# Row-maximum units in three PSUM banks, causal mask added by TensorE, constant shift in the stacks, value products between the two score passes

### What is the reference?

```python
xn = layernorm(x)
# first branch, s: 16 heads of 8, causal, over all 2048 tokens
q, k, v = xn @ Wq.T, xn @ Wk.T * 8 ** -0.5, xn @ Wv.T
s = layernorm(softmax(mask(q @ k.T)) @ v) * gamma + beta;  s = s @ Wo.T
# second branch, f ("FFN"): rmsnorm, rotary q and k with a norm for each head,
# 16 query heads on 4 key heads, causal attention, a sigmoid gate, @ Wo,
# then a top-1 router over 8 experts (hidden size 256)
result = x + s * silu(f)
```

### Which lines change?

1. Units use three banks, 4, 5 and 7, always the one whose last use is oldest (`oldest()` in `bank_uses`). Bank 7 is still used by turns and works.
2. The causal mask of the 256 diagonal units comes from TensorE: after the unit's 4 matmuls, 4 more of N = 128 add a triangle of -1e30 (`MASK`, 64 rows, loaded from DRAM into `EXTRA` and cast to bf16 by GpSimd at step 22). VectorE reads every unit with the plain reduction. The mask of the custom instruction leaves the constants, the new one comes as an input of its own.
3. The FFN shift is placed in the two more rows of `QA` by `constant_shift(b)`, 4 DMAs for a buffer from a row `SHB` that two small VectorE instructions build. FFN scores use 58 rows, and the exponentials have no bias operand. `ones` and `constant_shift` for buffers 0 and 1 stand at the start of SP's order; the third follows the load of slot 5.
4. The order of a step is scores(n, 0), part 0, values, turn, part 1, scores(n, 1), part 2, works. VectorE's order follows.

```diff
@@ -233,6 +233,10 @@
 def bank_uses():
 
     out = []
+
+    def oldest():
+        return min((4, 5, 7), key=lambda bank: max(i for i, use in enumerate(out) if use[1] == bank))
+
     ring = [4, 5, 7, 0, 1, 2, 3]
     for i, w in enumerate(PROLOGUE):
         out.append((w, ring[i % 7], "A" if w[0] == "X" else "D"))
@@ -244,12 +248,12 @@
         if n == LAG:
             out.append((("values", 0), 6, None))
         parts = maxima_at(n)
-        for u in (*parts[0], *parts[1]):
-            out.append((("unit", unit_number(u)), 4 + unit_number(u) % 2, "M"))
+        for u in parts[0]:
+            out.append((("unit", unit_number(u)), oldest(), "M"))
         if ended(n - LAG - 1) is not None:
             out.append((("turn", ended(n - LAG - 1)), 7, "D"))
-        for u in parts[2]:
-            out.append((("unit", unit_number(u)), 4 + unit_number(u) % 2, "M"))
+        for u in (*parts[1], *parts[2]):
+            out.append((("unit", unit_number(u)), oldest(), "M"))
         for name, k in works(n):
             if name == "M":
                 if k < NT:
@@ -289,11 +293,13 @@
 C_LN1, C_GAMMA, C_BETA, C_LN2, C_BG, C_QN, C_KN = range(7)
 L_WA, L_WO, L_WG, L_BO, L_WR, L_BR = 0, 512, 640, 768, 896, 904
 NL = 912
-K_ID, K_TRI, K_CM, K_EARLIER, K_BEFORE, K_RANK, K_TOK, K_SPARE, K_TILE, K_J = 0, 128, 256, 768, 904, 968, 976, 992, 1015, 1038
-NK = 1054
-
-
-def build(nc, x, front, late, const, W12, out):
+K_ID, K_TRI, K_EARLIER, K_BEFORE, K_RANK, K_TOK, K_SPARE, K_TILE, K_J = 0, 128, 256, 392, 456, 464, 480, 503, 526
+NK = 542
+M_EYE = BPC * P
+NMASK = M_EYE + STRIP
+
+
+def build(nc, x, front, late, const, masks, W12, out):
     with ExitStack() as ctx:
         def sb(name, shape, dt=F32):
             return ctx.enter_context(nc.sbuf_tensor(name, shape, dt))
@@ -542,11 +554,24 @@
             for c in range(1, NC):
                 sp.dma_start(XN[:, 4 * c:4 * c + 4, :], xv[:, 4 * c:4 * c + 4, :]).then_inc(s_x[c], 16)
             sp.dma_start(LAT[:, :], late).then_inc(s_lc, 16)
+            sp.dma_start(EXTRA[:, 0:NMASK], masks).then_inc(s_ml, 16)
 
             def ones(b):
                 for e in range(2):
                     sp.dma_start(KA[64 * e + STACK:64 * e + ROWS, b, :, :, :].rearrange("p c h (t s) -> p (c h t) s", s=P),
                                  ONEB[:, :].unsqueeze(1).broadcast_to([2, NC * PAIRS * BPC, P])).then_inc(s_one, 16)
+
+            def constant_shift(b):
+                for row in (STACK, STACK + 1, 64 + STACK, 64 + STACK + 1):
+                    sp.dma_start(QA[row:row + 1, b, :, :, :].rearrange("p c h (t s) -> p (c h t) s", s=P),
+                                 SHB[:, row % 2, :].unsqueeze(1).broadcast_to([1, NC * PAIRS * BPC, P])).then_inc(s_cs, 16)
+
+            sp.wait_ge(s_1b, 1)
+            for b in range(NBUF):
+                ones(b)
+            sp.wait_ge(s_cb2, 1)
+            constant_shift(0)
+            constant_shift(1)
 
             def store_ffn(c):
                 sp.wait_ge(s_lo, 2 * c + 1)
@@ -570,9 +595,6 @@
                 sp.wait_ge(s_wk[c % 2], 16 * PARTS * (c // 2 + 1))
                 for slot in range(2):
                     load(sp, slot, c, (0,) if c == 0 else (0, 1))
-            sp.wait_ge(s_1b, 1)
-            for b in range(NBUF):
-                ones(b)
             for c in range(NC):
                 store_first(c, 0)
                 store_first(c, 1)
@@ -598,6 +620,8 @@
                     sp.wait_ge(s_sc, 2 * (at(k - NBUF, NS - 1) + 1))
                     for c in range(NC):
                         load(sp, k, c, (0, 1))
+                    if k == FFN_SLOT:
+                        constant_shift(k % NBUF)
                 if name == "shift":
                     shift(k)
                 if name == "zeros":
@@ -753,6 +777,9 @@
                 if n == 12:
                     gp.wait_ge(s_nrm, 1)
                     gp.tensor_tensor(SC[:, 1:2], SC[:, 0:1], MHALF[:, 0:1], ALU.pow).then_inc(s_pw, 1)
+                if n == 22:
+                    gp.wait_ge(s_ml, 16)
+                    gp.tensor_copy(MASK[:, :], EXTRA[:, 0:NMASK]).then_inc(s_cm, 1)
                 if n == 20:
                     link(gp.memset(ZERO[:, :], 0.0))
                     gp.sem_inc(s_zz, 1)
@@ -904,8 +931,7 @@
                         if n == 0 and p == 0:
                             act.wait_ge(s_const, 1)
                         w = width(SEQ[n][1])
-                        shift = QKM[:, 0:1] if SLOT_GROUP[SEQ[n][0]] < NKV else 0.0
-                        act.activation(PR[:, (2 * n + p) % RING, :, 0:w], PS[:, 2 * p:2 * p + 2, 0:w], ACT.Exp, bias=shift)\
+                        act.activation(PR[:, (2 * n + p) % RING, :, 0:w], PS[:, 2 * p:2 * p + 2, 0:w], ACT.Exp)\
                            .then_inc(s_ex, 1)
                 if n == at(NG - 1, NS - 1):
                     read(act, ("y", NT - 1))
@@ -970,14 +996,19 @@
                 w = item_width(item)
                 e, pr = UNIT_HALF[hh], UNIT_PAIR[hh]
                 rows = slice(64 * e, 64 * e + STACK)
-                bank = PS[:, 4 + u % 2, :]
+                bank = PS[:, BANK["unit", u], :]
                 if hh == 0 and qb % BPC == 0 and kc == 0:
                     loaded(SLOT_OF[a], c)
                 free(("unit", u))
                 for r in range(0, P, STRIP):
                     q = qb % BPC * P + r
                     last = pe.matmul(bank[r:r + STRIP, 0:w], QA[rows, b, c, pr, q:q + STRIP],
-                                     KA[rows, b, kc, pr, 0:w], start=True, stop=True)
+                                     KA[rows, b, kc, pr, 0:w], start=True, stop=kc < c)
+                if kc == c:
+                    pe.wait_ge(s_cm, 1)
+                    for r in range(0, P, STRIP):
+                        last = pe.matmul(bank[r:r + STRIP, w - P:w], MASK[64 * e:64 * e + 64, M_EYE:M_EYE + STRIP],
+                                         MASK[64 * e:64 * e + 64, r // STRIP * P:(r // STRIP + 1) * P], start=False, stop=True)
                 last.then_inc(s_mm, 1)
                 half[0] = e
 
@@ -996,12 +1027,14 @@
                     pe.wait_ge(s_ex, 2 * (n - 1) + p + 1)
                 if p == 0 and s == FIRST[c]:
                     loaded(slot, c)
-                    if not ffn:
-                        pe.wait_ge(s_one, 32 * NBUF)
+                    pe.wait_ge(s_one, 32 * NBUF)
+                    if ffn:
+                        pe.wait_ge(s_cs, 64 * (2 if slot < FFN_SLOT else 3))
+                    else:
                         before = sum(1 for j in range(slot) if j % NBUF == b and SLOT_GROUP[j] >= NKV)
                         pe.wait_ge(s_sh[b][c], 32 * (before + 1))
                 for e in (1 - half[0], half[0]):
-                    rows = slice(64 * e, 64 * e + (STACK if ffn else ROWS))
+                    rows = slice(64 * e, 64 * e + ROWS)
                     for kb, q0, start in parts:
                         for r in range(0, P, STRIP):
                             key = kb % BPC * P + r
@@ -1148,15 +1181,18 @@
                 work(name, k)
             for n in range(END):
                 parts = maxima_at(n)
-                for p in range(2):
-                    if n < N:
-                        scores(n, p)
-                    for unit in parts[p]:
-                        max_unit(unit)
+                if n < N:
+                    scores(n, 0)
+                for unit in parts[0]:
+                    max_unit(unit)
                 if 0 <= n - LAG < N:
                     values(n - LAG)
                 if ended(n - LAG - 1) is not None:
                     turn(ended(n - LAG - 1))
+                for unit in parts[1]:
+                    max_unit(unit)
+                if n < N:
+                    scores(n, 1)
                 for unit in parts[2]:
                     max_unit(unit)
                 for name, k in works(n):
@@ -1295,6 +1331,9 @@
             link(dve.tensor_tensor(QKM[:, 0:1], QKM[:, 0:1], QKM[:, 1:2], ALU.mult))
             link(dve.tensor_scalar(QKM[:, 1:2], QKM[:, 0:1], -SCALE * HD, BOUND, ALU.mult, ALU.add))
             link(dve.tensor_scalar(QKM[:, 0:1], QKM[:, 1:2], 0.0, None, ALU.min))
+            link(dve.tensor_copy(SHB[:, 0, :], QKM[0:1, 0:1].broadcast_to([1, P])))
+            dve.tensor_tensor(SHB[:, 1, :], QKM[0:1, 0:1].broadcast_to([1, P]), SHB[:, 0, :], ALU.subtract)\
+               .then_inc(s_cb2, 1)
             link(dve.tensor_scalar(HBG, col(C_BG), 0.5, None, ALU.mult))
             link(dve.tensor_scalar(HGAMMA, col(C_GAMMA), 0.5, None, ALU.mult))
             link(dve.tensor_scalar(HBETA, col(C_BETA), 0.5, None, ALU.mult))
@@ -1340,13 +1379,7 @@
                 dve.wait_ge(s_mm, u + 1)
                 w = item_width(item)
                 top = MP[:, BPC * (HG * (qb // BPC) + UNIT_HEAD[hh]) + qb % BPC, kc:kc + 1]
-                bank = PS[:, 4 + u % 2, 0:w]
-                if kc == qb // BPC:
-
```

(27 more changed lines are left out.)

### What did one profiled run look like?

How to read it: one execution, slowest core, us unless ns; L and a number is a source line. 1 busy time by engine, 2 the same in 40 slices (tenths; PEclk the granted TensorE clock), 3 DMA queues, 4 the chain that set the end, 5 groups by cost and what they waited for, 6 DMA issues and landing times.

```text
span 800.7 us, 28924 instructions
## 1 busy us (share of the span) xinstructions
PE 673.8 (84%) x12295; PEld 218.3 (27%) x12295; DVE 548.2 (68%) x1492; ACT 600.1 (75%) x682; POOL 184.6 (23%) x357
## 2 busy tenths in 40 slices
PE   1368877889989899899988888888888988999994
PEld 1122222222222222222222222223232222355542
DVE  6885431777778777676678877777787877545436
ACT  1167977778877788888987787877777687888882
POOL 4363104011012011201120103120032055225241
PEclk9997989999999999999999999999999999999996
DMA  3112224104112000100021001100000050435523
GB/s 117 56 50 61 59 73 150 52 3 78 47 38 63 23 3 6 49 22 2 3 64 33 3 2 48 49 3 2 3 3 2 2 167 27 122 100 172 159 79 89
DMA packets 35852, 41.72 MB, mean 52 GB/s; under 512 B 5916, under 2 KB 26396, under 8 KB 35724
## 3 DMA queue, kind: packets, MB, share of 16 engines
q1 hardware_dynamic: 34052, 36.69, 15.6%
q0 software_dynamic: 1248, 2.57, 1.0%
q10 hardware_dynamic: 424, 0.62, 0.2%
HBM read 29.39 MB, written 10.24 MB: 49 GB/s over the span
## 4 chain that ended last, share of the span: by engine, by line
PE 55%; DVE 19%; ACT 8%; issue 8%; SPq 7%; DMA 2%; POOL 0%; POOLq 0%; ACTq 0%; DVEq 0%
PE PS L1030 25%; PE PS L979 13%; PE PS L1008 8%; ACT PR L908 7%; DVE MP L1349 7%; PE PS L934 6%; DVE PS L1346 4%; SPq L529 2%; SPq L530 2%; PE PS L1040 1%; DMA k_shared<-WORKQ 1%; SPq L532 1%; SPq L533 1%; DVE MP L1346 1%; DVE OT L1370 1%
## 5 line engine op out<-in xcount | busy, mean ns | idle before, releaser
L908 ACT ACTIVATE PR<-PS,QKM 128x1024 f32<-128x1024 f32 (+1 forms) x288 | 287.8, 1068 | 40.3 <-PE PS L1008 39.3
L908 ACT ACTIVATE PR<-PS 128x1024 f32<-128x1024 f32 (+1 forms) x288 | 264.9, 976 | 61.6 <-PE PS L1008 59.5
L1349 DVE TENSOR_REDUCE MP<-PS 128x1 f32<-128x512 f32 x384 | 248.6, 685 | 75.9 <-PE PS L979 73.6
L1030 PE MATMUL PS<-PR,VA 128*18 128x512 f32 (+3 forms) x2560 | 295.0, 543 | 1.2 <-DVE OT L1370 0.6
L1008 PE MATMUL PS<-QA,KA 56*32 56x512 bf16 (+7 forms) x5120 | 237.6, 355 | 31.4 <-ACT PR L908 26.8
L979 PE MATMUL PS<-KA,QA 56*32 56x512 f16 (+3 forms) x2560 | 203.9, 350 | 45.6 <-DVE MP L1349 26.5
L720 POOL TENSOR_SCALAR_AFFINE_SELECT PR<-PR 128x256 f32<-128x256 f32 x256 | 102.3, 417 | 454.7 <-ACT PR L908 452.1
L1346 DVE CUSTOM_DVE_ANT_0 PS<-PS,CON 128x128 f32<-128x128 f32 (+3 forms) x256 | 122.9, 506 | 49.7 <-PE PS L979 46.2
L979 PEld LDWEIGHTS PS<-KA,QA 56*32 56x32 bf16 x2560 | 58.2, 89 | 212.6 <-DVE MP L1349 116.4
L1008 PEld LDWEIGHTS PS<-QA,KA 56*32 56x32 f16 (+1 forms) x5120 | 67.3, 90 | 161.5 <-ACT PR L908 138.5
L1030 PEld LDWEIGHTS PS<-PR,VA 128*18 128x18 f32 x2560 | 46.8, 97 | 94.1 <-issue 87.4
(11 more groups left out here) (178 smaller groups left out, 390.3 us busy)
## 6 DMA issues: line engine op xcount, KB each, us to landing
WORKQ<-in_W SPq DMA_DIRECT2D x16, 450.0 KB, 3.9
QA<-q_parts SPq DMA_DIRECT2D x124, 48.0 KB
WORKK<-in_W SPq DMA_DIRECT2D x7, 450.0 KB, 3.3
KA<-k_parts SPq DMA_DIRECT2D x64, 48.0 KB
q_parts<-WORKQ SPq DMA_DIRECT2D x4, 384.0 KB, 2.9
q_parts<-WORKK SPq DMA_DIRECT2D x4, 384.0 KB, 3.9
expert_tokens<-ZERO SPq DMA_DIRECT2D x1, 1483.5 KB, 10.2
KA<-k_shared SPq DMA_DIRECT2D x60, 24.0 KB
```

The lines of the kernel that those rows point to most:

```text
L908: act.activation(PR[:, (2 * n + p) % RING, :, 0:w], PS[:, 2 * p:2 * p + 2, 0:w], ACT.Exp, bias=shift)\
L1030: last = pe.matmul(PS[STRIP * hh:STRIP * hh + 2 * VW, 6, q0:CH], VA[:, slot % 2, kb, hh, VW * (1 - place):VW * (3 - place)], PR[:, (2 * n ...
L1349: dve.reduce_max(top, bank, AX).then_inc(s_mr, 1)
```

### How fast was the old version?

| | |
|---|---|
| median of 3 runs | 800.93 us (800.92 to 801.12) |
| profiled execution | 802.43 us, span of its instructions 800.7 us |
| busy: TensorE, ScalarE, VectorE, GpSimd | 673.8, 600.1, 548.2, 184.6 us |
| granted TensorE clock, mean | 0.977 |

### What happened to the run time?

New time over old: 0.9626, so faster.

The changed kernel takes 770.39 us (median of 4 runs, 768.59 to 773.58) against 800.92. The ratio is 0.9626, 95% interval 0.9591 to 0.9662. The forecast was 763 us in a range of 742 to 786; the gain is 30.5 us where the sum said 38.1.

The account below looks back on a forecast made before the run. Engines waiting for each other bound the kernel: TensorE behind VectorE's reductions with two unit banks, else the exponentials' double buffer. 47.3 - 6 - 6 - 5 = 30.3, plus 7.8 at the start, 38.1 us: 763 us, 80% range 742 to 786.

Parts of the forecast that it names:

- the two cycle times: Steps before: 2.50 us with three or more units, 2.00 (first branch) or 2.08 (FFN) with two; all 2.09 after.
- Third bank and order, 47.3 us before charges: Steps 34 on: 0.41 us gained per step of three or more units, 0.09 lost per first-branch step of two.
- TensorE's own sum: Steps of three units: TensorE needs 1.9 us, below the 2.09 path; no change claimed once experts fill it in slot 7.
- Bank 7, charged 5 us: 38 works share the bank with units; one in three waits 0.7 us, half on the path: 4, with turns 5.
- rival 1: The wait moves to bank 7 and VectorE, all 38 works wait 0.7 us: 785 us, chance 0.16.
- VectorE, charged 6 us: Slots 2 to 6: VectorE is late next in runs of three-unit steps, 1 us a slot.
- The mask, charged 6 us: 256 diagonal units: mask matmuls cost 0.05 us each group, half on path; rows 8 (overlapping strips) preferred to a serial rate.
- The start, 7.8 us: Up to step 33: both ScalarE waits before casts go, 3.8 us; no bias operand 4, nothing more in later FFN slots.
- The signs: Right: unit waits under 60 us, slots 2 to 4 at 76 to 80, cast waits gone; wrong: work waits beyond 15.
- Rival 4: The third bank does not free TensorE, whose weight load waits for something else: 800 to 806 us, chance 0.03.
- rival 3: Slower: mask matmuls wait until the unit has drained, TensorE becomes the bound: 818 us, chance 0.05.
- rival 2: Masks, VectorE and bank 7 cost nothing, start and slots gain more: 736 us, chance 0.10.

Follow-up runs that it names:

- experiment 1: The changed kernel with the old order of a step (both score passes ahead of the value products): 763.42 us, ratio 0.9537.
- experiment 11: The kernel before with the third bank for units alone (column before+bank): 779.79 us, ratio 0.9716.
- experiment 4: The changed kernel with the FFN shift as bias operand again and the ones written behind the loads of slots 0 and 1: 782.18 us, ratio 0.9757.
- experiment 7: The changed kernel with second- and third-part units kept off bank 7 in steps whose works use it: 758.81 us, ratio 0.9473.
- experiment 6: The changed kernel with each group of four mask matmuls issued twice: 776.16 us, ratio 0.9697.
- experiment 3: The changed kernel with the causal mask of diagonal units added by VectorE's custom instruction again: 768.64 us, ratio 0.9588.
- experiment 12: The changed kernel with units kept off bank 7 before works, old order from step 72, mask by VectorE again: 747.9 us, ratio 0.9334.
- the six programs: The changed kernel and five follow-up kernels with the same code up to step 33; they take 92.1 to 95.5 us there.
- experiment 8: The changed kernel with the FFN shift as bias operand again, the ones still early in SP's order: 776.71 us, ratio 0.9689.
- experiment 2: The changed kernel with units in banks 4 and 5 alone: 795.16 us, ratio 0.9926.

### Why the prediction came out as it did

**What bounds before.** That the second bank's reuse stands in TensorE's way was read rightly: giving the third bank back costs 24.8 us, adding it to the kernel before brings 21. Where it stands was not, and the two cycle times did not describe single steps. From the starts of the exponentials, means in us over the steps from 34 to 256 that have neither a work nor a turn (first the FFN slots, then the first branch):

```
units in a step   before        after         old order     before+bank
two               2.18, 2.08    2.10, 2.00    1.95, 1.88    2.06, 1.88
three             2.28, 2.20    2.12, 2.20    2.09, 2.10    2.17, 2.08
four and more     2.76, 2.72    2.37, 2.32    2.35, 2.28    2.45, 2.23
```

My 2.50 for all with three or more and 2.00 or 2.08 for the rest gave the slots' sums since the errors cancelled (steps with works or turns are longer still), and agreement in three sums did not show it. "A step of two units has no such loop" was wrong: with nothing but the third bank added they get 0.12 to 0.20 us shorter, where I had put nothing. The gain of 0.41 that I gave to every step of three or more is there from four units on (0.39 and 0.40); in steps of three it is 0.16 (0.09 of it the bias operand's, by experiment 4) and 0.00. The order's loss of 0.09 in steps of two is 0.15 and 0.12 (after against the old order), and it is there in steps of three too, 0.03 and 0.10. That the sum came near is in part luck.

**Third bank and order, 47.3 us before charges.** By stretch, expected and found: steps 34 to 71 12.2 and 11.7; slot 2 6.8 and 4.4; slot 3 4.7 and 4.3; slot 4 8.3 and 6.6; slot 5 7.7 and 1.1; slot 6 6.4 and -1.5; slot 7 1.2 and -5.4. The charges took 17 us off without a place, and the first four fit with them, slot 3 by luck: 3.0 of its 4.3 us are the bias operand's (experiment 4), for which I had put nothing there, and some 2 of the 11.7 in steps 34 to 71 as well. The last three are where the sum failed. Of that the granted clock makes 0.9 to 1.6 us in slot 5 and 1.6 in slot 6; two terms explain most of the rest.

**The order in slot 7, and in TensorE's sum, put at nothing.** "After them experts fill TensorE" was right, and the conclusion, no change, was wrong: there every microsecond of TensorE counts, and the order costs it 0.26 us in the step shown, and 5.1 us over steps 260 to 287, 0.18 a step on their mean. The step that failed is TensorE's own sum: it was drawn up for steps with units ("seven half passes of 0.21 us in pairs"), and for these steps not at all. In this stretch no unit stands beside the passes, and with the value products between them they do not overlap (0.34 each against 0.56 for both); the works behind the second pass take 0.14 more. The chain above and experiment 1 show the cost. The Trainium skill ("TensorE: Matmul & The Clock Gate", Step-by-step: what each phase is for) says that a weight load is pulled ahead of running matmuls when its rows of the array do not conflict, or into the background weights. The trace is in keeping with a limit of that kind: the second score pass's first weight load begins 0.98 us after the value products' matmuls began (684.55 after 683.57), only at their end. But in the trace before, the works' weight loads, on all 128 rows as well, begin 0.26 us before the value products end (720.42, the end at 720.68), so the rows alone do not decide. No run here separates the cause inside the array, and this stays an explanation that was not tested.

**Bank 7, charged 5 us.** The mechanism is rival 1's, and its size 11.6 us by experiment 7, between my 5 and rival 1's 27. The mis-sized part is how often works wait, and how long: I took one work in three and 0.7 us, 9 us of waits, and the trace has 25 waits of 1.05 us on their mean, 26.3 us, nearly rival 1's 27. That half of it would be on the path was about right: 11.6 of 26.3. Most of it lies in slots 5 and 6, with the FFN works: in the stretch from 430 to 640 us the works' weight loads wait 20.5 us for VectorE (11.7 of them the strips', 2.9 L1125's, 5.9 at the three other lines).

**VectorE, charged 6 us.** Not isolated. The 142 us of waits left on units and 16% of the chain are in keeping with a VectorE that is late in runs of units, but no run prices it.

**The mask, charged 6 us.** Measured 5.8 for a second group, by experiment 6, and taken for the first as well; the choice of rows 8 over the serial rate holds, since 83 us would have been plain. That VectorE's saving pays for it (experiment 3) fits; experiment 12 hints that it does not fully.

**The start, 7.8 us.** The two profiles differ by 10.2 us in steps 0 to 33 (102.3 against 92.1), but their granted clock differs there too, 0.88 against 0.96, and after is the shortest of its six. Up to the start of step 28 the two terms can be told apart: 125.4 us with the ones late (experiment 4), 121.7 with the ones early (experiment 8), 119.3 after. The place of the ones is worth 3.7 us, as charged (3.8), although "both waits go" did not happen. The bias operand is worth 2.4 there or less (the six programs start step 28 at 119.3 to 121.6), in place of my 4. The step that failed is "there it buys nothing more" for the later FFN slots: with the bias operand steps 34 to 71 take 2.1 us more and slot 3 takes 3.0 more, in experiments 4 and 8 alike. In all part 3 is worth 11.8 us (experiment 4), 6.3 of it by the bias operand (experiment 8), most of which is those 5.1. Of the 5.5 by the ones' place the trace places 3.7; the runs of experiment 8 spread over 3.9 us, so the rest is not shown.

**The signs.** Of the right ones came the lengths of slots 2 to 4 (77.7, 76.0, 78.8 us) and the exponentials of 1.02 us; the units' waits did not fall under 60 (142), and the waits before the casts did not go. Of the wrong ones came one, waits of works beyond 15 us (26.3): it pointed at the term that was worth 11.6.

**Rival 4 and rival 3** are out by experiments 2, 11 and 6; rival 2, which put nothing on the path for bank 7, by experiment 7.

### What carries over to other kernels?

Before moving a short TensorE step between long ones, look at what its neighbours are: two passes of the same shape side by side cost 0.56 us, apart 0.34 each. This took 5.1 us of the 28 steps in which TensorE had no pause, and 2.2 us of the 108 steps of slots 2 to 4. A bank shared between a fast ring and rare works needs a rule for the step before each work; one line in the table of banks was worth 11.6 us, over a third of the whole change. A cycle model that fits sums over slots is to be held against single steps of each kind too. And before a few microseconds between two traces are put down to the code, their granted clock is to be compared: here it made up to 1.6 us in a slot and 2.5 in four steps.

### What was not expected of the hardware?

- 48 f32 strips of N = 128 took 1.31 us behind value products and 1.45 behind a score pass: the work is the same, what stands before it is not.
- A second group of four mask strips of N = 128, each 0.215 us by the record, cost 0.047 us of busy time and 0.023 of the end.
- An exponential with a `[128, 1]` bias operand took 1112 to 1116 ns, without one 1023, for the same tile.
- The same code took 92.1 us in slot 6 at a granted clock of 1.00 and 93.7 at 0.98, and 12.6 us in steps 28 to 33 at 1.00 and 15.1 at 0.77.
